# Decay exponentials in four groups in the later value blocks, sums of next weights one slot later, two more FFN operands cast ahead

## The diff under test

The value weights of round 0 are loaded by the sync engine's queue, cast between the first LoRA rows, and their low parts are made on GpSimd in place of VectorE. The decay exponentials, sixteen in one piece behind value block 0, are computed in four groups of four behind value blocks 4 to 7; fifteen tables lie in the first half of `acc` and one in `tab`, and they are stored to HBM in round 4. At the two attention renewals GpSimd forms the sums of the next weights one slot later, behind the low part of the output weights. At the FFN renewal the casts of B21 and T2 move one slot ahead, their low parts are made in slots 13 and 14 together with those of B11 and T3, and `o_low` of the last slot is done in the next slot.

```diff
@@ -140,7 +140,7 @@
         h_in, a_tok = rows[:, :, 0:D], rows[:, :, D:ROW]
-        tables = acc[:, :, :].rearrange("p t n -> p (t n)")[:, 0:HEADS * TAB].rearrange("p (h n) -> p h n", h=HEADS)
+        tables = acc[:, 0:HT, :].rearrange("p t n -> p (t n)")[:, 0:(HEADS - 1) * TAB].rearrange("p (h n) -> p h n", n=TAB)
         exponent_i = wraw[:, 0, 0:TAB].bitcast(I32)
@@ -263,6 +263,10 @@
+        def table_of(h):
+
+            return tables[:, h, :] if h < HEADS - 1 else tab[:, :]
+
         def late_ln(b):
@@ -288,8 +292,8 @@
-        AHEAD = {12: (B11,), 13: (B21, T3), 14: (T2,)}
-        LOW_AHEAD = {13: B11, 14: B21}
+        AHEAD = {12: (B11, B21), 13: (T3, T2)}
+        LOW_AHEAD = {13: (B11, B21), 14: (T3, T2)}
         NOTHING = {"sums": False, "scaled": None, "added": None, "stats": None, "factors": None, "turned": None}
@@ -300,6 +304,8 @@
                 sp.dma_start(b_raw[row:row + RANK, :], lora_b).then_inc(b_in, DMA)
+            for x in range(KC):
+                sp.dma_start(v_raw[:, x, :], v_w[0, x]).then_inc(v_loaded_w[x], DMA)
             sp.dma_start(slope[:, :], slopes.broadcast_to([P, HEADS])).then_inc(slope_in, DMA)
@@ -344,9 +350,10 @@
                             sp.dma_start(v_raw[:, x, :], v_w[(r + 1) % GROUPS, x]).then_inc(v_loaded_w[x], DMA)
-                if r == 0:
+                if r == GROUPS:
                     sp.wait_ge(tab_masked, 1)
-                    sp.dma_start(t_store.rearrange("h p n -> p h n"), tables).then_inc(tab_stored, DMA)
+                    sp.dma_start(t_store[0:HEADS - 1].rearrange("h p n -> p h n"), tables).then_inc(tab_stored, DMA)
+                    sp.dma_start(t_store[HEADS - 1], tab[:, :]).then_inc(tab_stored, DMA)
                 if r < 2:
@@ -359,7 +366,7 @@
             load_v(Slot(0, 1, 0))
-            sp.wait_ge(tab_stored, DMA)
+            sp.wait_ge(tab_stored, 2 * DMA)
             def load_table(c):
@@ -578,15 +585,18 @@
             gather(1)
+            for x in range(KC):
+                pool.wait_ge(v_hi_done[x], 1)
+                minus(v_lo[:, x, :], v_raw[:, x, :], v_hi[:, x, :].bitcast(F32)).then_inc(v_ready[x], 1)
             gather(2)
                 pool.wait_ge(tab_exp, h + 1)
-                last = nc.gpsimd.affine_select(out=tables[:, h, 0:P], in_=tables[:, h, 0:P], compare_op=ALU.is_ge,
+                last = nc.gpsimd.affine_select(out=table_of(h)[:, 0:P], in_=table_of(h)[:, 0:P], compare_op=ALU.is_ge,
                                                fill=0.0, base=0, pattern=[[1, P]], channel_multiplier=-1)
             nc.gpsimd.memset(ssq[:, :], 0.0).then_inc(ssq_zero, 1)
-            pool.wait_ge(tab_stored, DMA)
+            pool.wait_ge(tab_stored, 2 * DMA)
             nc.gpsimd.memset(acc[:, 0:HT, :], 0.0).then_inc(acc_zero, 1)
@@ -611,6 +621,8 @@
                     low_ow(pp.s)
+                if isinstance(c.s, int) and c.s == HEADS:
+                    unit_sums(n)
                 low_unit(n, None if late["factors"] is None else lambda: late_factors(late["factors"]))
@@ -628,7 +640,6 @@
                     low_x(B22, quadrant(xraw, 1, 1), renew)
-                    unit_sums(n + 1)
                 if not c.first:
@@ -661,14 +672,15 @@
                     low_ow(c.s - 2 if c.first or c.second else c.s - 1)
+                if c.first:
+                    unit_sums(c.unit + 1)
                 if not (static and j == CHUNKS - 1):
                     elif renew is not None:
-                        low_unit(c.unit + 1, lambda: low_x(T2, staged(renew % 2, T2), renew))
-                        low_x(T3, staged(renew % 2, T3), renew)
+                        low_unit(c.unit + 1)
                         low_x(T1, staged(renew % 2, T1), renew)
@@ -684,9 +696,9 @@
                     add_scaled(1, late["added"])
-                if isinstance(j, int) and half == 0 and j in LOW_AHEAD:
-                    k2 = LOW_AHEAD[j]
-                    low_x(k2, quadrant(xraw, {B11: 0, B21: 1}[k2], 0), 3)
+                if isinstance(j, int) and half == 0:
+                    for x in LOW_AHEAD.get(j, ()):
+                        low_x(x, quadrant(xraw, x, 0) if x in (B11, B21) else staged(1, x), 3)
@@ -780,7 +792,7 @@
             def decay_table(h):
-                nc.scalar.activation(tables[:, h, :], exponent[:, :], ACT.Exp, scale=slope[:, h:h + 1]
+                nc.scalar.activation(table_of(h), exponent[:, :], ACT.Exp, scale=slope[:, h:h + 1]
                                      ).then_inc(tab_exp, 1)
@@ -788,18 +800,14 @@
-            act.wait_ge(const_step, 2)
-            for x in range(KC):
-                act.dma_start(v_raw[:, x, :], v_w[0, x]).then_inc(v_loaded_w[x], DMA)
             act.wait_ge(b_in, 3 * DMA)
             nc.scalar.copy(loraB[:, :], b_raw).then_inc(b_hi_done, 1)
-            for x in range(KC - 1):
-                split_v(x, 0)
             for c in range(BT):
                 first_lora_rows(c)
-                if c == 0:
-                    split_v(KC - 1, 0)
+                if c:
+                    split_v(c - 1, 0)
             lora_high(1)
+            split_v(KC - 1, 0)
             keep_lora_rows(1)
@@ -835,13 +843,13 @@
             act.wait_ge(consts_in, DMA)
-            v_block(0)
-            act.wait_ge(exponents, 4)
-            act.wait_ge(slope_in, DMA)
-            for h in range(HEADS):
-                decay_table(h)
-            for m in range(1, 2 * GROUPS):
+            for m in range(2 * GROUPS):
                 v_block(m)
+                if m >= GROUPS:
+                    act.wait_ge(exponents, 4)
+                    act.wait_ge(slope_in, DMA)
+                    for h in range(GROUP * (m - GROUPS), GROUP * (m - GROUPS + 1)):
+                        decay_table(h)
             v_block(2 * GROUPS)
@@ -1154,8 +1162,6 @@
                 half, beta = START[n] // 2, START[n] % 2
-                if n == 2:
-                    dve.wait_ge(tab_stored, DMA)
                 for c in range(BT):
@@ -1199,11 +1205,7 @@
                                     ).then_inc(b_ready, 1)
-            for x in (0, 1):
-                split_v(x, 0)
             first_lora_low(0)
-            for x in (2, 3):
-                split_v(x, 0)
             for c in range(BT):
@@ -1423,8 +1425,9 @@
                     o_low(c.s - 1, 1)
-                if static and half == 0 and 11 <= j < 15:
-                    x_sum_of(3, j - 10)
+                if static and half == 0:
+                    for step in {11: (1,), 12: (2, 3), 13: (4,)}.get(j, ()):
+                        x_sum_of(3, step)
                 if late["stats"] is not None:
@@ -1432,7 +1435,11 @@
                 add_x22(u, qq[:, 1, :])
+                if carried is carry_chunk:
+                    o_low(c.s - 1, 0)
                 add_x21(u, qq[:, 0, :])
+                if carried is carry_chunk:
+                    o_low(c.s - 1, 1)
                 if not c.first and not c.second:
@@ -1466,8 +1473,9 @@
                 f_multiply(c, 1)
-                o_low(c.s, 0)
-                o_low(c.s, 1)
+                if gen is None:
+                    o_low(c.s, 0)
+                    o_low(c.s, 1)
```

## What the kernel has to compute

```python
h = W[x] + (lora_A[:, x]^T @ lora_B^T) * 2.0
a = layernorm(h)
q, k, v = split(silu(a @ w_qkv.T))              # per head
# per head, scanned over blocks of the sequence:
o = (q * q_decay) @ kv + ((q @ k.T) * diag_decay) @ v     # diag_decay = exp(-slope * (i - j)), i >= j
kv = block_decay * kv + (k * k_decay).T @ v
h = h + (sigmoid(a @ w_gate.T) * rmsnorm(o) * norm_w) @ w_out.T
b = layernorm(h)
h = h + (silu(b @ w_gate2.T) * (b @ w_up.T)) @ w_down.T
```

## Where the time went without the edit

| | before |
|---|---|
| time, median of 3 | 1622.23 us (1620.66 to 1623.91) |
| the profiled execution: time / span | 1620.95 us / 1619.2 us |
| TensorE busy | 1582.5 us (98%) |
| VectorE / ScalarE / GpSimd busy | 1085.3 / 732.4 / 993.5 us |
| TensorE's waits for other engines, the largest | 9.8 us at the very start, 6.3 us at 41.6 us |
| HBM traffic | 100.93 MB read, 31.47 MB written |

### Its profile

The page is one execution under the profiler, slowest core; times in us unless marked ns, Lnnn a source line. Parts: engine busy times, 40 slices in busy tenths (PEclk is TensorE's granted clock), DMA queues, the critical chain, the costliest instruction groups (busy, mean ns, idle before and its releaser), DMA issues.

```text
span 1619.2 us, 24987 instructions
## 1 busy us (share of the span) xinstructions
PE 1582.5 (98%) x8000; PEld 1326.9 (82%) x8000; DVE 1085.3 (67%) x1718; ACT 732.4 (45%) x1259; POOL 993.5 (61%) x1003
## 2 busy tenths in 40 slices
PE   6899999999999999999999999999999999999998
PEld 4678788888888888788888888887778877888887
DVE  6524125666665766666677657677998789777777
ACT  5544335444454346345545544553434444333332
POOL 4200137666766667777777666678786669655552
PEclk9999999999999999999999999999999999999999
DMA  6645532211221121222213112113121111411111
GB/s 196 206 143 157 152 111 66 67 55 60 71 62 54 65 72 62 65 95 66 83 61 98 63 52 69 61 61 132 57 98 53 56 43 46 156 58 45 52 58 65
DMA packets 97389, 133.41 MB, mean 82 GB/s; under 512 B 6128, under 2 KB 45040, under 8 KB 97312
## 3 DMA queue, kind: packets, MB, share of 16 engines
q1 hardware_dynamic: 95456, 127.05, 24.7%
q0 software_dynamic: 1280, 4.33, 0.9%
q10 hardware_dynamic: 576, 1.05, 0.2%
HBM read 100.93 MB, written 31.47 MB: 82 GB/s over the span
## 4 chain that ended last, share of the span: by engine, by line
PE 85%; POOL 6%; DVE 5%; ACT 1%; issue 1%; DMA 1%; POOLq 0%; ACTq 0%
PE bank_b L1486 7%; PE bank_b L1488 7%; PE bank_b L1487 7%; PE bank_a L1486 5%; PE bank_a L1488 5%; PE bank_a L1487 5%; PE bank_c L1488 4%; PE bank_c L1487 4%; PE bank_c L1486 4%; PE bank_st L1635 3%; PE bank_st L1487 2%; PE bank_st L1488 2%; PE bank_st L1486 2%; PE bank_kv L1486 2%; PE bank_kv L1487 2%; PE bank_kv L1488 2%
## 5 line engine op out<-in xcount | busy, mean ns | idle before, releaser
L488 POOL TENSOR_TENSOR w_lo<-wsum,w_hi 128x512 fp32r<-128x512 f32 x160 | 214.6, 1341 | 120.3 <-ACT w_hi L753 79.4
L494 POOL TENSOR_TENSOR wsum<-wraw 128x256 f32<-128x256 f32 x80 | 60.9, 761 | 284.7 <-DMA wraw<-attn_w 225.3
L488 POOL TENSOR_TENSOR w_lo<-wraw,w_hi 128x512 fp32r<-128x512 f32 (+1 forms) x160 | 165.0, 1042 | 55.4 <-ACT w_hi L758 34.1
L1486 PE MATMUL bank_b<-xs_hi,w_hi 128*128 128x512 f32 x448 | 175.6, 392 | 2.1 <-DVE u L1256 1.5
L1488 PE MATMUL bank_b<-xs_hi,w_lo 128*128 128x512 f32 x448 | 175.0, 391 | 0.0
L1487 PE MATMUL bank_b<-xs_lo,w_hi 128*128 128x512 f32 x448 | 174.7, 390 | 0.0
L867 ACT CAST o_hi<-o 128x512 fp32r<-128x512 f32 x128 | 79.0, 617 | 141.1 <-DVE o L1407 97.3
L1288 DVE TENSOR_TENSOR o_lo<-o,o_hi 128x512 fp32r<-128x512 f32 x128 | 131.1, 1035 | 2.0 <-ACT o_hi L867 1.5
L753 ACT CAST w_hi<-wsum 128x512 fp32r<-128x512 f32 x80 | 49.8, 623 | 179.3 <-POOL wsum L488 93.5
L488 POOL TENSOR_TENSOR ow_lo<-ow_raw,ow_hi 128x512 fp32r<-128x512 f32 x63 | 88.2, 1400 | 49.8 <-ACT ow_hi L775 49.8
L1486 PE MATMUL bank_c<-xs_hi,w_hi 128*128 128x512 f32 x288 | 112.4, 390 | 2.1 <-issue 1.8
(11 more groups left out here) (342 smaller groups left out, 4490.4 us busy)
## 6 DMA issues: line engine op xcount, KB each, us to landing
wraw<-attn_w SPq DMA_DIRECT2D x48, 512.0 KB, 3.7
v_store<-v_out SPq DMA_DIRECT2D x64, 256.0 KB, 2.2
v_toks<-v_store SPq DMA_DIRECT2D x32, 512.0 KB, 3.6
wraw<-ffn_w SPq DMA_DIRECT2D x32, 512.0 KB, 3.7
ow_raw<-wo SPq DMA_DIRECT2D x32, 256.0 KB, 2.6
ow_raw<-wd SPq DMA_DIRECT2D x32, 256.0 KB, 2.6
v_raw<-v_w SPq DMA_DIRECT2D x28, 256.0 KB, 4.3
tab<-t_store SPq DMA_DIRECT2D x32, 128.5 KB, 3.1
```

The lines of the kernel that those rows point to most:

```text
L488: return nc.gpsimd.tensor_tensor(to, x, y, ALU.subtract)
L494: nc.gpsimd.tensor_tensor(wsum[:, 2, :], wraw[:, 1, 0:256], wraw[:, 1, 256:512], ALU.add).then_inc(w_sum, 1)
L1486: nc.tensor.matmul(to, w[0], x[0], start=start, stop=False, skip_group_check=True)
```

## Expected

TensorE, busy for 98% of the span, was taken as the bound, leaving only its waits and slow stretch. Terms -6.3 - 1.6 - 3.2 + 2.7 = -8.4 us gave 1613.8 us, range 1609.0 to 1619.0.

## Timing with the edit

The kernel needs nearly the same time, 0.38% more.

The changed kernel is slower: 1628.11 us (median of 7, 1626.25 to 1629.43) against 1621.74 us, ratio 1.0038 with a 95% interval of 1.0026 to 1.005. The forecast was 1613.8 us.

What follows compares the result with a forecast made beforehand.

Steps and rivals of the forecast that it cites:

- the exponentials in value blocks 4 to 7 lie where ScalarE has room: Value blocks four to seven: ScalarE is less than half busy, so extra table loads cost nothing and the whole 6.3 us counts.
- the table store, the zeroing behind it: Value stage, slow side: delays there eat the 8 us, FFN renewal loses 6 us, ending at 1626 us; slower 0.03.
- The wait behind the exponentials: Between first and second value block: TensorE's wait for token columns cast after the exponentials goes, 6.3 us gained.
- The slow clock behind it: Behind the 6.3 us wait: four microseconds at a granted clock of 0.60 return to full, 1.6 us gained.
- The sums of the next weights behind the low output weights: Two operand renewals: TensorE's 1.6 us wait at each for GpSimd's low output weights goes, 3.2 us gained.
- The FFN renewal: GpSimd without slack, 3.44 us more in each of two slots: TensorE waits about 4 and 1 us; net 2.7 us lost.

## Looking back

### Why the prediction was wrong

- **Main cause of the slower time.** The prediction said that the exponentials in value blocks 4 to 7 lie where ScalarE has room, and that it could count the whole 6.3 us wait. It costed the exponentials and not what comes after them in other engines' programs. The step that failed is this one: the store of the tables moves with them, from 60.5 us to 151.6 us, and the first unit's weights stand behind it. The store lands at 164 us, GpSimd zeroes `acc` and forms the weight sums only then, ScalarE waits 18.1 us for these sums ahead of its value activations, and TensorE waits 10.5 us and loses 1.5 us more to the lower clock. The weights themselves, loaded behind the store by the same engine, land only at 165.2 us, so most of the delay was there before the zeroing added 2.4 us (an estimate from the rows). With ScalarE's casts alone moved two value blocks later the kernel took 1614.94 us in place of 1628.11 us. In two kernels without the change's start and FFN parts, the same move alone made 1610.39 us out of 1623.33 us.
- The prediction named "the table store, the zeroing behind it" as the way to the slow side, but only in a case with a chance of 3%, and worked out no time for the chain. All that was needed could be read before: the store in round 4 follows that round's value stores, the first unit's weights are loaded behind it, and ScalarE's casts for them stand behind value block 9. ScalarE already waited 7.5 us for these sums in the kernel before, and the activation behind them ended 0.05 us ahead of the matmul that needed its bank (166.57 against 166.62 us). TensorE did not wait there, but nothing was to spare.
- **The wait behind the exponentials, 6.3 us: right.** The LoRA matmul that had waited 6.35 us waits no more; from the second token block to it the kernel gained 6.4 us. The slow clock behind it gave back 1.5 us, forecast 1.6 us.
- **The sums of the next weights behind the low output weights, 3.2 us: the total is near by luck, the term was half.** Both waits of 1.6 us for the low output weights are gone. But at each of the two renewals there are two new ones of 0.7 us, on bank_b and bank_c, where there was 0.1 to 0.2 us before (that the later sums cause them, through ScalarE's casts, is argued and was not tried). So each renewal gained 0.7 us, 1.4 us together. The other 1.6 us of the 3.0 us read from the traces is a stretch at half clock at 700 us (slot 17) that the changed kernel did not show. Two other kernels with the later sums showed it at the same place in their profiled executions (the one with the low value parts back on VectorE, and the one with the tables and sums changed but the old order of casts), so its absence is not the gain of this edit.
- **The FFN renewal (two more operands cast and made low ahead), 2.7 us lost: right in direction and cause.** The lag grew by 3.35 us from 1110 us to 1377 us. The wait for the low output weights was 2.2 us and not 4 us, because four subtractions in a row took 5.96 and 5.03 us, not twice the 3.44 us that was read from a pair. The clock's cost behind it, 1.6 us, was not in the sum, nor 1.6 us that the lag grew by from 1307 to 1318 us, where VectorE now forms two sums in a slot (that these cause it is read from the trace); the old waits that went gave 2.4 us back. With the FFN part put back alone the kernel took 1623.02 us (one execution) in place of 1628.11 us; 3.5 us of that gain lie in this part of the kernel, the rest ahead of it.
- **The start (low parts of the first value weights on GpSimd, casts between the LoRA rows): missed.** The prediction had no term for it, and it lost 2.8 us. With the low parts of the value weights back on VectorE the first value matmul came 1.75 us earlier. So VectorE's short subtractions beside GpSimd's (1.03 and 1.23 us in place of 0.17 us) were the larger part, and ScalarE's added casts could not be more than the remaining 1.0 us.
- **Sum.** Forecast: -6.3 - 1.6 - 3.2 + 2.7 = -8.4 us. Read from the traces: +2.8 - 6.4 - 1.5 + 12.0 - 3.0 + 3.35 = +7.25 us; the spans of the two profiled executions differ by 7.5 us, and some tenths lie between the rows. The medians differ by 6.4 us. The kernel without the change's start and FFN parts, and with ScalarE's casts two blocks later so that the chain is gone, gained 11.6 us (1610.39 against 1621.98 us). The three terms for the wait, the slow clock and the renewals explain 10.9 us of that, 1.6 us of it being the slow stretch at 700 us.

### What to carry to other kernels

When work moves to a quiet stretch, follow its results, not only its busy time: who stores it, who waits for that store, and what stands behind each of these waits in an in-order program. Here ScalarE was busy for 14.3 of 45 us where the work was put (92 to 137 us of the kernel before), and the kernel still lost 12 us through the sync engine, GpSimd, ScalarE and TensorE. That TensorE does not wait at a place does not mean that there is slack: compare the end of what frees its bank with the start of the matmul that takes it. An early cast for a later stage belongs where its input is long ready, or behind work that TensorE needs sooner. A wait of TensorE can cost more than its length: three here (6.3, 10.5 and 2.2 us) were followed by another 1.5 to 1.6 us lost at a lower granted clock, but the same wait of 2.2 us in one more kernel was not.

### What the runs showed of the hardware

- VectorE's 16-column subtraction took 0.17 us alone and 1.03 to 1.23 us when it started inside a subtraction of GpSimd; it ended with it. The Trainium skill, "SBUF — State Buffer", section "SBUF: two separate sides", says that a VectorE operation with two SBUF inputs and a GpSimd operation that reads SBUF take one shared pair of ports in turn, each for a whole instruction; the trace agrees (14.34 against 14.37 us).
- Behind an idle stretch of 10.5 us TensorE was granted 0.50 and then 0.61 of its clock, behind 2.2 us of idle time 0.65 over four microseconds. With the table store issued earlier the same 2.24 us of idle time were followed by a granted clock of 1.00. The clock also fell without such a wait: at 696 us of the kernel before, after 35 us in which no wait of TensorE was over 0.14 us, where it was 0.57 over the next four microseconds, and at 700 us of a kernel with the later sums, 0.57 over four microseconds too. What sets off such a stretch stays open.
- The store of the tables (15 tables, 1927.5 KB) took 11.9 us from issue to landing behind the value stores and 10.2 us ahead of them. The 512 KB of weights issued behind it took 10.0 and 9.4 us in these two kernels, where the same load took 5.0 us in the kernel before and the median of such loads is 3.7 us.
- A switch of ScalarE between Silu and Exp cost 1.28 us each way, and no more was seen around it: exponentials start at 96.35 us behind a table load at 95.05 us. The Trainium skill, "ScalarE: Activation LUTs", section "What ACT_TABLE_LOAD costs", gives 1283 ns for the load, which the trace bears out, and another 1380 ns of drain with each switch, which it does not: the load starts at 98.08 us behind exponentials that end at 98.06 us. None of the eight loads held up TensorE.
